# The last three result tiles summed on VectorE and stored plainly, the last in halves; three batches of x stored during attention

**Profiler page.** One profiled execution on the slowest core, in us unless ns is written; L12 is line 12 of the kernel. 1 busy time (PEld: TensorE's weight loads), 2 busy tenths in 40 slices (PEclk: granted clock), 3 DMA queues, 4 the chain that ended last, 5 costly groups with the idle time before them and its releaser, 6 DMA issues. The chain is left out here.

```text
span 963.2 us, 14033 instructions
## 1 busy us (share of the span) xinstructions
PE 791.9 (82%) x4693; PEld 384.9 (40%) x4731; DVE 815.3 (85%) x1257; ACT 686.6 (71%) x1153; POOL 320.8 (33%) x514
## 2 busy tenths in 40 slices
PE   7302077888999999998868999999999999988844
PEld 3102064545666666666623333322333233322222
DVE  5889996889999999999576888898888988899785
ACT  3869777546877877877637777776777777766765
POOL 6153300010543344343344333333333333333324
PEclk9756598899999999999988999999999999999969
DMA  8403140000011011012931222333333332000078
GB/s 307 184 1 103 72 175 1 1 1 1 1 33 34 1 35 34 1 34 54 121 58 34 43 43 44 43 43 42 43 43 43 43 43 43 2 2 2 2 213 137
DMA packets 49528, 51.91 MB, mean 54 GB/s; under 512 B 7600, under 2 KB 38320, under 8 KB 48944
## 3 DMA queue, kind: packets, MB, share of 16 engines
q1 hardware_dynamic: 44080, 46.42, 21.6%
q0 software_dynamic: 5376, 4.59, 3.0%
HBM read 34.34 MB, written 16.25 MB: 53 GB/s over the span
## 5 line engine op out<-in xcount | busy, mean ns | idle before, releaser
L656 ACT ACTIVATE mem<-ps 128x512 f32<-128x512 f32 x512 | 281.1, 609 | 109.8 <-PE ps L900 106.7
L1523 DVE TENSOR_REDUCE mem<-ps 128x2 f32<-128x1024 f32 x256 | 306.1, 1222 | 61.8 <-PE ps L921 56.1
L900 PE MATMUL ps<-mem 99*128 99x512 bf16 x512 | 179.4, 385 | 7.0 <-ACT mem L656 4.6
L921 PE MATMUL ps<-mem 96*128 96x512 bf16 x512 | 154.9, 384 | 15.1 <-DVE mem L1523 14.8
L941 PE MATMUL ps<-mem 128*32 128x512 f32 x1024 | 136.2, 605 | 0.2 <-issue 0.2
L900 PEld LDWEIGHTS ps<-mem 99*128 99x128 bf16 x512 | 48.8, 97 | 168.3 <-ACT mem L656 107.5
L1436 DVE TENSOR_TENSOR mem<-mem 128x1024 f32<-128x1024 f32 x64 | 77.9, 1217 | 0.4
L1437 DVE TENSOR_TENSOR mem<-mem 128x1024 f32<-128x1024 f32 x64 | 77.9, 1218 | 0.0
L869 PE MATMUL ps<-mem 128*128 128x128 f32 x512 | 72.9, 286 | 3.4 <-ACT mem L607 3.4
L1151 POOL TENSOR_TENSOR mem<-mem 128x256 f32<-128x256 f32 x32 | 25.2, 788 | 135.6 <-DVE mem L1563 135.6
L858 PE MATMUL ps<-mem 128*128 128x512 bf16 x253 | 67.0, 387 | 3.8 <-DVE mem L1501 3.5
(11 more groups left out here) (244 smaller groups left out, 1340.2 us busy)
## 6 DMA issues: line engine op xcount, KB each, us to landing
mem<-q_parts SPq DMA_DIRECT2D x96, 128.0 KB, 4.1
q_parts<-mem SPq DMA_DIRECT2D x24, 256.0 KB, 3.0
mem<-in_x SPq DMA_DIRECT2D x4, 1024.0 KB, 10.4
mem<-in_L_ffn_w_gate SPq DMA_DIRECT2D x4, 1024.0 KB, 14.5
mem<-in_L_ffn_w_up SPq DMA_DIRECT2D x4, 1024.0 KB, 6.6
mem<-in_L_ffn_w_down SPq DMA_DIRECT2D x4, 1024.0 KB, 6.7
out<-mem SPq DMA_DIRECT2D x16, 256.0 KB, 3.0
out<-mem POOLq DMA_DIRECT2D x16, 256.0 KB, 3.9
```

Source lines behind the costliest of these rows:

```text
L656: act.activation(PT[:, g % 2 * TB + n // G, n % G, :], ST[:, BANKS[n], :], ACT.Exp, scale=HD ** -0.5).then_inc(e_ok, 1)
L900: pe.matmul(ST[:, BANKS[n], :], KS[0:ROWS, d, k, t * P:(t + 1) * P], QS[0:ROWS, d, G * k + j, :], start=True, stop=True).then_inc(st_ps, 1)
L921: ins = pe.matmul(SM[half(u, c)][:, h, :], QS[0:KROWS, d, G * k + 2 * (c % 2) + h, t * P:(t + 1) * P], KS[0:KROWS, d, k, :], start=True, s ...
L1523: v.tensor_reduce(MX[:, g % 2, 2 * (c % 2):2 * (c % 2) + 2, c // 2:c // 2 + 1], SM[half(u, c)], AX.X, ALU.max, negate=True).then_inc(mx_ok, 1)
```

**Old kernel.**

| | before |
|---|---|
| time, median of 3 (lowest to highest) | 965.49 us (964.96 to 966.75) |
| profiled execution: time, span | 964.98 us, 963.2 us |
| VectorE busy, share of the span | 815.3 us, 85% |
| TensorE busy | 791.9 us, 82% |
| ScalarE busy | 686.6 us, 71% |
| GpSimd busy | 320.8 us, 33% |
| mean busy share of the 16 DMA engines: attention, 600 to 880 us | 0.24 (34 GB/s) |
| the same, 920 to 935 us | 0.78 (253 GB/s) |
| the same, 935 to 958 us | 0.89 (148 GB/s) |
| SyncE issues its 16 stores of x | 917.27 to 927.25 us |
| first accumulating DMA issued by GpSimd | 929.92 us |

**Reference program.**

```python
x = x + graph_attention(ctx, layernorm(x), Wq, Wk, gamma)
x = x + ternary_ffn(layernorm(x), w_gate, w_up, w_down)
x = x + attention(layernorm(x), ctx, ctx)        # 32 query heads, 8 key heads
def ffn(x, weight):                              # on layernorm(x)
    x8, sx = quant_e4m3(x)                       # one scale for the whole tensor
    w8, sw = quant_e4m3(weight)
    return ((x8 @ w8.T) * (sx * sw)).astype(bfloat16)
x = x + ffn(layernorm(x), weight)
```

**Patch.** The stores of x for batches 0, 1 and 2 are issued by SyncE in attention, in units 4 to 7 of the next batch, once the batch's eight units have been added. Only tile 12 is stored as x in `fp8_product`. Tiles 0 to 12 are accumulated by DMA as before. For tiles 13, 14 and 15 VectorE adds x and the product into a buffer of its own, after its last rounding, and SyncE stores the sum. The last tile goes through product, copy, addition and store in two halves of 256 columns, the second in another bank. TensorE now multiplies tile 14 ahead of transposing tile 15.

```diff
+DIRECT = 3
+
+def store_rows(sp, m, i):
+    sp.dma_start(m["out"][i // TB, (i % TB) * P:(i % TB + 1) * P, :], m["X"][:, i, :]).then_inc(m["x_out"], 16)
...
             # SyncE in attention, step(u, g, b, ...)
+                if head and g >= TB and b:
+                    sp.wait_ge(add_ok, KV * b)
+                    store_rows(sp, m, (b - 1) * TB + g - TB)
...
+    OS = a.take([DIRECT, D])
+    LAST, HALF = NT - 1, D // 2
...
         def _(pool):
-            pool.wait_ge(x_out, 16 * NT)
-            for i in range(NT):
+            pool.wait_ge(m["x_out"], 16 * (NT - DIRECT))
+            for i in range(NT - DIRECT):
                 pool.wait_ge(o_ok, i + 1)
                 pool.dma_start(out[...], OB[:, i % 4, :], accum_op=ALU.add).then_inc(added[i % 4], 16)
...
         def _(v):   # after the last group
+            for i in range(NT - DIRECT, NT):
+                for h in range(2 if i == LAST else 1):
+                    cols = slice(h * HALF, (h + 1) * HALF) if i == LAST else slice(0, D)
+                    v.wait_ge(o_ok, i + 1 + h)
+                    v.tensor_tensor(OS[:, i - NT + DIRECT, cols], m["X"][:, i, cols], OB[:, i % 4, cols], ALU.add).then_inc(os_ok, 1)
...
             def product(i):
-                act.wait_ge(o_ps, i + 1)
                 if i >= 4:
                     act.wait_ge(added[i % 4], 16 * (i // 4))
-                act.activation(OB[:, i % 4, :], ps[:, 2 + i % 2, :], ACT.Copy, scale=SO[:, 0:1]).then_inc(o_ok, 1)
+                for h in range(2 if i == LAST else 1):
+                    cols = slice(h * HALF, (h + 1) * HALF) if i == LAST else slice(0, D)
+                    act.wait_ge(o_ps, i + 1 + h)
+                    act.activation(OB[:, i % 4, cols], ps[:, 2 + i % 2 + 2 * h, cols], ACT.Copy, scale=SO[:, 0:1]).then_inc(o_ok, 1)
...
             for i in range(NT):
-                if i + 1 < NT:
+                if i + 1 < LAST:
                     transposes(i + 1)
...
-                for k in range(KT):
-                    ins = pe.matmul(ps[:, 2 + i % 2, :], YT[:, i % 2, k, :], m["WOT"][:, k, :], start=k == 0, stop=k == KT - 1)
-                ins.then_inc(o_ps, 1)
+                for h in range(2 if i == LAST else 1):
+                    cols = slice(h * HALF, (h + 1) * HALF) if i == LAST else slice(0, D)
+                    for k in range(KT):
+                        ins = pe.matmul(ps[:, 2 + i % 2 + 2 * h, cols], YT[:, i % 2, k, :], m["WOT"][:, k, cols],
+                                        start=k == 0, stop=k == KT - 1)
+                    ins.then_inc(o_ps, 1)
+                if i + 1 == LAST:
+                    transposes(LAST)
...
         def _(sp):
-            for i in range(NT):
-                sp.dma_start(out[...], m["X"][:, i, :]).then_inc(x_out, 16)
+            for i in range((B - 1) * TB, NT - DIRECT):
+                store_rows(sp, m, i)
+            for i in range(NT - DIRECT, NT):
+                for h in range(2 if i == LAST else 1):
+                    cols = slice(h * HALF, (h + 1) * HALF) if i == LAST else slice(0, D)
+                    sp.wait_ge(os_ok, i - NT + DIRECT + 1 + h)
+                    sp.dma_start(out[..., cols], OS[:, i - NT + DIRECT, cols]).then_inc(s_out, 16)
+            sp.wait_ge(s_out, 16 * (DIRECT + 1))
```

More of the change, by code:

```diff
@@ L117, in program @@
         m["ZR"] = w.take([P], parts=TB * G)
+        m["out"], m["x_out"] = out, stack.enter_context(nc.semaphore("x_stored"))
         m["ld"] = [stack.enter_context(nc.semaphore(f"stacks_loaded_{n}")) for n in range(4)]
@@ L1676, in fp8_product @@
     names = ("row_amax", "amax_in_rows", "scales_ready", "scaled", "rounded", "rounded_transposed_ps", "rounded_transposed",
-             "product_ps", "product_bf16", "x_stored")
-    (am_ok, ax_ps, sc_ok, y_ok, r_ok, yt_ps, yt_ok, o_ps, o_ok, x_out) = (sem(n) for n in names)
+             "product_ps", "product_bf16", "sum_ready", "sum_stored")
+    (am_ok, ax_ps, sc_ok, y_ok, r_ok, yt_ps, yt_ok, o_ps, o_ok, os_ok, s_out) = (sem(n) for n in names)
+    LAST, HALF = NT - 1, D // 2
     added = [sem(f"product_added_{n}") for n in range(4)]
@@ L1689, in _ @@
             for n in range(4):
-                pool.wait_ge(added[n], 16 * NT // 4)
+                pool.wait_ge(added[n], 16 * len(range(n, NT - DIRECT, 4)))
         @block.vector
@@ L1766, in _ @@
                     pe.wait_ge(o_ok, i - 1)
-                for k in range(KT):
-                    ins = pe.matmul(ps[:, 2 + i % 2, :], YT[:, i % 2, k, :], m["WOT"][:, k, :], start=k == 0, stop=k == KT - 1)
-                ins.then_inc(o_ps, 1)
+                for h in range(2 if i == LAST else 1):
[6 more added lines that the diff above has]
+                    transposes(LAST)
         @block.sync
         def _(sp):
-            for i in range(NT):
-                sp.dma_start(out[i // TB, (i % TB) * P:(i % TB + 1) * P, :], m["X"][:, i, :]).then_inc(x_out, 16)
+            for i in range((B - 1) * TB, NT - DIRECT):
[4 more added lines that the diff above has]
+                    sp.wait_ge(os_ok, i - NT + DIRECT + 1 + h)
+                    sp.dma_start(out[i // TB, (i % TB) * P:(i % TB + 1) * P, cols],
+                                 OS[:, i - NT + DIRECT, cols]).then_inc(s_out, 16)
+            sp.wait_ge(s_out, 16 * (DIRECT + 1))
 _INS = ["x", "ctx_512", "L0_xattn_Wq", "L0_xattn_Wk", "L0_xattn_gamma_raw", "L0_ffn_w_gate", "L0_ffn_w_up",
```

**Effect.** About level: a run takes 0.28% less time than it did.

| | before | after |
|---|---|---|
| time, median of 8 (lowest to highest) | 964.81 us (963.1 to 966.75) | 961.98 us (960.17 to 963.44) |
| profiled execution: time, span | 964.98 us, 963.2 us | 962.55 us, 960.5 us |
| last rounding of VectorE ends | 954.20 us | 954.95 us |
| last packet of the output ends | 960.96 us | 959.80 us |
| from the last rounding to the last packet | 6.76 us | 4.85 us |

The ratio is 0.9972 with a 95% interval of 0.9961 to 0.9982, that is 1.7 to 3.8 us off 964.8 us, 2.7 us in the middle. (Over eight runs the kernel before is 0.7 us quicker than over its first three, 964.81 us in place of 965.49 us.)

A forecast was written before the change was run, and what follows sets the result against it. VectorE's rounding was taken to pace the last stage. The last store landing near 960.0 us instead of 961.2 us, with the same 2.0 us behind it, was put at 1.3 us off, to 964.2 us, range 962.9 to 965.5.

The forecast's parts named there:

- VectorE's rounding sets the pace, and only the way out behind it pays: Last stage: VectorE's last rounding ends at 954.20 us, everything else one tile's way out behind; the change must pay there.
- Moving the stores of x into attention brings nothing: Stores of x hold back GpSimd's first accumulation, but VectorE's rounding pace stays the same; no gain expected from moving them.
- The last landing comes 1.2 to 1.3 us earlier: End of last stage: last sum ready near 957.65 us, last store landing near 960.0 us instead of 961.2 us.
- The same 2.0 us stand behind the landing: End of the kernel: the span closes 2.0 us after the last transfer, before and after the change.
- The way to the other side: Attention: twelve stores delay query and key loads by 3 us, ending at 967.2 us; slower by over 0.2%: chance 0.08.

**Why the prediction was wrong: one term left the same that was not.**

The main cause of the 2.7 us (964.81 to 961.98 us) is that the output's last three tiles no longer leave as accumulating transfers that GpSimd issues and waits for. SyncE's plain stores of VectorE's sums land 1.9 us sooner behind VectorE's last rounding, and GpSimd's closing instruction, 1.36 us that stood behind the last landing before, now runs beneath them. From the end of VectorE's last rounding to the end of the span it was 9.0 us before and 5.6 us after. With that part done alone, and the stores of x left where they were, the kernel took 961.49 us, ratio 0.9967, and 5.9 us. The traces also show steps on the way, each measured from the end of the last rounding to the end of the span: with the same sums stored plainly, but issued and waited for by GpSimd, it was 8.0 us; with SyncE issuing them and GpSimd waiting, 7.1 us; with SyncE doing both, 5.6 us. These are one trace each, and the same ending gave 5.6 and 5.9 us in two traces.

**VectorE's rounding sets the pace, and only the way out behind it pays.** Right. The stretch from the first rounding to the end of the last was 33.6 us in both kernels.

**Moving the stores of x into attention brings nothing.** Right as far as it can be measured: done alone it gave a ratio of 0.9992 (0.9981 to 1.0003) and 9.1 us behind the last rounding. The stores of x did hold back GpSimd's first accumulation, as the forecast said, by 0.7 us: counted from VectorE's first rounding it was issued after 9.3 us before and after 8.6 us with those stores moved, alone or with the rest. VectorE's roundings took 33.6 us all the same.

**The last landing comes 1.2 to 1.3 us earlier.** The mechanism was right and the size too small. The forecast put the last sum 3.45 us behind the last rounding and the landing 2.35 us behind that; they measured 3.2 and 2.0 us. (Its 961.3 us for the landing before was close, at 961.29 us.) Product 14 was 0.13 us earlier than thought, and the two half sums ran into each other. The last packet came 1.9 us earlier behind the rounding than before; 1.6 us in the two other kernels with the same stores.

**The same 2.0 us stand behind the landing.** This is the step that failed: the forecast carried the stretch between the last transfer and the end of the span over unchanged. From the last packet to the end it was 2.2 us before and 0.7 us after, so 1.5 us were gained that the sum left out. (The forecast's 2.0 us, in place of 2.2, came from slices of 0.475 us.)

What stands in this stretch is not computing but the end of the program: each engine runs a closing DRAIN, GpSimd gathers them, and the span ends 0.2 us behind the last of them. First the kernel before, then the changed one; a row gives the instruction, count, shortest, median and longest ns, and first and last start. POOLq and SPq are the sequencers of GpSimd and SyncE.

```profile
L1681 POOLq DRAIN  x1: 1363/1363/1363, 961.6 to 961.6; - x1
```

```profile
L1695 POOLq DRAIN  x1: 1118/1118/1118, 958.2 to 958.2; - x1
L1695 SPq DRAIN  x1: 7/7/7, 960.3 to 960.3; - x1
```

Before, the last accumulation's landing was counted at 961.29 us; GpSimd's wait went through at 961.31 us, its DRAIN ran from 961.58 to 962.94 us, and the span ended at 963.17 us. After, GpSimd had nothing left to wait for at 958.1 us, and its DRAIN ended at 959.35 us, ahead of the last landing at 960.15 us; SyncE's took 0.007 us, and the span ended at 960.55 us. So the 1.36 us of GpSimd's DRAIN are nearly all of the 1.5 us. The kernels with only the issuer or only the waiting engine changed agree:

| last transfers issued by | last wait on | last packet to end | GpSimd's DRAIN | its end, counted from the last landing |
|---|---|---|---|---|
| GpSimd (accumulating) | GpSimd | 2.2 us | 1.36 us | 1.65 us behind |
| GpSimd (plain) | GpSimd | 2.3 us | 1.45 us | 1.74 us behind |
| GpSimd (accumulating) | SyncE | 1.3 us | 4.77 us | 0.70 us behind |
| SyncE (plain) | GpSimd | 2.0 us | 1.12 us | 1.41 us behind |
| SyncE (plain) | SyncE | 0.7 us | 1.12 us | 0.81 us ahead |

Moving nothing but the last wait from GpSimd to SyncE in the kernel before took 0.9 us off this stretch, and moving it back to GpSimd in the changed kernel added 1.2 us. The issuer accounts for 0.2 to 0.5 us more: where GpSimd issued the last transfers its DRAIN was longer, and with SyncE at the wait it still ended 0.70 us behind their landing. Accumulation has no part in this stretch, since plain stores from GpSimd ended as late. The landing itself took 3.3 to 4.0 us for the last two accumulated tiles, against 2.3 us for the last plain stores by GpSimd and 1.9 to 2.2 us by SyncE (3.0 and 2.4 us for the last two with the last tile whole).

The Trainium skill, in "DMA: Bandwidth & Descriptors", section "Specifications", puts the first byte of a transfer at about 1 us on GpSimd's path and about 0.6 us on SyncE's. The traces agree in direction: the same half tiles landed after 2.3 us from GpSimd and after 1.9 to 2.2 us from SyncE.

**The sum against the time.** 1.6 to 1.9 us at the landing and 1.5 us behind it make 3.1 to 3.4 us, and the interval of the ratio is 1.7 to 3.8 us. Of the 2.2 us between the forecast of 964.2 us and the measured 961.98 us, 0.7 us is the kernel before, which the forecast took at 965.49 us and which measured 964.81 us over eight runs; the rest is the gain that was put too small. The two profiled spans differ by less, 2.6 us, because in the changed one the last stage happened to begin 0.8 us later (918.1 against 917.3 us). Over the traces of this case's eight kernels it began anywhere from 915.2 to 918.1 us, with x stored in attention or not. Of that 0.8 us, 0.5 us was already there at GpSimd's first addition in attention (529.0 against 529.5 us), long before the first store of x at 615.8 us.

**The way to the other side**, that stores of x in SyncE's order would hold attention up by 3 us, did not come about: with those stores alone the kernel took 964.30 us, against 964.48 us before. From GpSimd's first addition in attention to its last it was 384.0 to 384.3 us in the five traces with x stored there and 384.1 us in the three without, so the stores cost at most 0.3 us.

**Whether the halves pay** is shown by the trace alone: with the last tile whole, the end came 6.5 us behind the last rounding in place of 5.6 to 5.9 us, while the time, 961.85 us, is not distinguishable.

**What to carry to other kernels.**

Read the end of a trace in two pieces: to the last packet of the output, and from there to the end of the span, where the timeline shows nothing and the engines' closing instructions stand; do not carry the second from one design to another, as it depends on which engine still has to wait and close. Here the 1.36 us could have been read from the trace of the kernel before. Where the final transfers are small and the sum can be done on an engine that has just run out of work, let VectorE add and SyncE store and wait, and keep GpSimd's transfers and its last wait for tiles that land earlier, so that its DRAIN runs beneath the last stores. A change at the end of a kernel is best measured from the last instruction that both versions share, since the start of the stage wandered here by more than the whole gain.

**What the runs showed of the hardware that was not expected.**

From the last packet to the end of the span took 0.9 to 1.2 us longer with GpSimd at the last wait than with SyncE, whoever issued the transfers. GpSimd was not slow to notice the landing: its wait went through within 0.03 us of it in all four traces that end so. It was slow to end its program: its DRAIN took 1.12 us in the four traces in which SyncE issued the last stores and GpSimd's own transfers had landed before, and 1.36 to 1.45 us where it had just waited for its own, while SyncE's took 0.007 us where it held the last wait. Where GpSimd did not wait for its own last transfers, its DRAIN lasted 4.77 us, until 0.70 us behind their landing. What the DRAIN does in this time the traces do not show.

An accumulating issue kept GpSimd 0.86 to 0.89 us at the end, a plain issue 0.54 to 0.58 us.
